# Class tokens' first layers in products over 128 rows and paired products over 64 rows, with the bias added by VectorE

## The diff under test

The 192 features are split 128 + 64 rather than 96 + 96. The first weights are stored as 128 rows x 768 columns, and the last 64 rows in two halves: columns 0 to 383 on partitions 0 to 63, columns 384 to 767 on partitions 64 to 127. The class tokens' last 64 features are normalised twice, side by side, so that their transpose has them on both row halves. The columns are in two banks of 384 each. The bias comes as broadcast rows, which VectorE adds while it moves PSUM to SBUF; gelu then reads and writes SBUF, 768 columns at once. The v products over 128 rows now stand ahead of the last two transposes. Two of VectorE's memsets go.

```diff
-            a1_rows = a1_w.rearrange("a (k r) f -> a r k f", k=2)
             for a in range(NE):
-                sp.dma_start(a1[0:EH, a, :, :], a1_rows[a]).then_inc(a1_in, 16)
-            sp.dma_start(a1[EH:EH + 1, :, 0, :], a1_b.rearrange("(o a) f -> o a f", o=1)).then_inc(a1_in, 16)
+                sp.dma_start(a1[:, a, 0:F], a1_w[a, 0:P, :]).then_inc(a1_in, 16)
+            for side, (f0, f1) in enumerate(HALVES):
+                sp.dma_start(a1[side * ER:(side + 1) * ER, :, F:F + FH],
+                             a1_w[:, P:E, f0:f1].rearrange("a r f -> r a f")).then_inc(a1_in, 16)
+            for u in range(NU_E):
+                sp.dma_start(b1u[2 * B * u:2 * B * (u + 1), :], a1_b[u:u + 1, :].broadcast_to([2 * B, F])).then_inc(a1_in, 16)
...
             def hidden_u(j):
-                cols = slice(*HALVES[j])
-                for k in range(2):
-                    rows = EH + 1 - k
-                    for u in range(NU_E):
-                        tok = slice(2 * B * u, 2 * B * (u + 1))
-                        last = nc.tensor.matmul(bank[HU_BANK[j]][tok, 0:cols.stop - cols.start], x2T[0:rows, k, tok],
-                                                a1[0:rows, u, k, cols], start=(k == 0), stop=(k == 1))
-                last.then_inc(hu_ps, 1)
+                for u in range(NU_E):
+                    tok = slice(2 * B * u, 2 * B * (u + 1))
+                    nc.tensor.matmul(bank[HU_BANK[j]][tok, 0:FH], x2T[:, 0, tok], a1[:, u, j * FH:(j + 1) * FH],
+                                     start=True, stop=False)
+            def hidden_u_rest():
+                for u in range(NU_E):
+                    tok = slice(2 * B * u, 2 * B * (u + 1))
+                    for j in range(2):
+                        rows = slice(j * ER, (j + 1) * ER)
+                        last = nc.tensor.matmul(bank[HU_BANK[j]][tok, 0:FH], x2T[rows, 1, tok], a1[rows, u, F:F + FH],
+                                                start=False, stop=True)
+                        if u == NU_E - 1:
+                            last.then_inc(hu_ps, 1)
...
             hidden_u(1)
+            hidden_u_rest()
+            hidden_v(0)
+            hidden_v(1)
             transpose_ln2(3)
             transpose_ln2(4)
-            hidden_v(0)
-            hidden_v(1)
+            hidden_v_rest()
...
-            pe.wait_ge(hu_ready, 2)
+            pe.wait_ge(hu_ready, 1)
             transpose_hidden(hu, T, HU_BANK, huT_ps)
...
-            for dst, rows, banks, done, ready in ((hu, T, HU_BANK, hu_ps, hu_ready),
-                                                  (hv, 2 * PPAD, HV_BANK, hv_ps, hv_ready)):
-                for j, (a, b) in enumerate(HALVES):
-                    act.wait_ge(done, j + 1)
-                    nc.scalar.activation(dst[0:rows, a:b], bank[banks[j]][0:rows, 0:b - a], ACT.Gelu) \
-                        .then_inc(ready, 1)
+            act.wait_ge(hub_ready, 2)
+            nc.scalar.activation(hu[0:T, :], hu[0:T, :], ACT.Gelu).then_inc(hu_ready, 1)
+            act.wait_ge(hvb_ready, 2)
+            nc.scalar.activation(hv[:, :], hv[:, :], ACT.Gelu).then_inc(hv_ready, 1)
...
+            def normalise_class(g):
+                dve.wait_ge(rs_ready, len(GROUPS1) + g + 1)
+                sides = dict(scalar1=mv[0:T, 1, CLS, 0:1], scalar2=rs[0:T, 1, CLS:CLS + 1], op0=ALU.subtract, op1=ALU.mult)
+                nc.vector.tensor_scalar(xn2[0:T, CLS, 0:P], h1[0:T, CLS, 0:P], **sides).then_inc(xn2_ready, 1)
+                nc.vector.tensor_scalar(xn2[0:T, CLS, P:EW].rearrange("p (s f) -> p s f", s=2),
+                                        h1[0:T, CLS, P:E].rearrange("p (o f) -> p o f", o=1).broadcast_to([T, 2, ER]),
+                                        **sides).then_inc(xn2c_ready, 1)
+            def add_bias_u(j):
+                dve.wait_ge(hu_ps, j + 1)
+                cols = slice(*HALVES[j])
+                nc.vector.tensor_tensor(hu[0:T, cols], bank[HU_BANK[j]][0:T, 0:FH], b1u[:, cols], ALU.add).then_inc(hub_ready, 1)
...
             split_tokens(3)
+            add_bias_u(0)
             split_tokens(4)
+            add_bias_u(1)
+            add_bias_v(0)
+            add_bias_v(1)
             dve.wait_ge(ge_ready, 1)
```

More of the change, by code:

```diff
@@ L67 @@
 EPS_RMS, EPS_LN = 1e-4, 1e-5
-HALVES = ((512, F), (0, 512))
+FH = F // 2
+HALVES = ((0, FH), (FH, F))
 NP = 6
@@ L73 @@
 NSUM = C * G + 1
-EARLY, MASKS, PMASKS = 11, 17, 12
+EARLY, MASKS, PMASKS = 11, 15, 12
 POOLED = (1, 3)
@@ L111, in vit_tower @@
         w2 = sb("w2", [128, M, E])
-        a1 = sb("a1", [EH + 1, NE, 2, F])
+        a1 = sb("a1", [P, NE, F + FH])
+        b1u = sb("b1u", [T, F])
+        b1v = sb("b1v", [P, F])
         a2 = sb("a2", [128, NE, M, E])
@@ L115, in vit_tower @@
         b2v = sb("b2v", [T, E])
-        gw = sb("gw", [EH, 2, NCLS, 2])
+        gw = sb("gw", [P, 2, NCLS, 2])
         ident = sb("ident", [128, 128])
@@ L181, in vit_tower @@
         xn2 = z_buf
-        x2T = sb("x2T", [EH + 1, 2, T])
+        x2T = sb("x2T", [P, 2, T])
         x2_hi, x2_lo = (h[:, 0:2 * (NTOK - T)].rearrange("r (k n) -> r k n", k=2) for h in (nT_hi, nT_lo))
@@ L194, in vit_tower @@
         yu_sb = y_sq
-        x2P = sb("x2P", [EH + 1, 2, 2, PPAD])
+        x2P = sb("x2P", [P, 2, 2, PPAD])
         hc = sb("hc", [T, 2, E])
@@ L225, in vit_tower @@
          ve_ready, xn_ready, q_ready, kd_ready, max_ready, sub_ready, sum_ready, inv_ready, ov_ready,
-         h1_ready, xn2_ready, x2l_ready, gate_step, hc_ready, eT_ready, yu_ready, part_ready, cls_ready, res_ready) = sems(
+         h1_ready, xn2_ready, x2l_ready, gate_step, xn2c_ready, hub_ready, hvb_ready, hc_ready, eT_ready, yu_ready, part_ready, cls_ready, res_ready) = sems(
             "masks xr_ready xtd_ready mask_step pick_ready ms1_ready y_ready ss_ready eps_ready stat_ready mv_ready "
             "ve_ready xn_ready q_ready kd_ready max_ready sub_ready sum_ready inv_ready ov_ready "
-            "h1_ready xn2_ready x2l_ready gate_step hc_ready eT_ready yu_ready part_ready cls_ready res_ready")
+            "h1_ready xn2_ready x2l_ready gate_step xn2c_ready hub_ready hvb_ready hc_ready eT_ready yu_ready part_ready cls_ready res_ready")
         (sq_ready, xta_ready, pz_ready, xn2x_ready, ms2_ready, xnT_ready, w1_high, k_ready, e_ready, pT_ready, kp_ready, oa_ready,
@@ L280, in _ @@
                     sp.dma_start(wo[2 * D * s:2 * D * (s + 1), p, :], wo_rows[s, p]).then_inc(wo_in, 16)
-            for k in range(2):
-                sp.dma_start(gw[:, k, :, :], g_w[:, k * EH:(k + 1) * EH, :].rearrange("i r g -> r i g")) \
-                    .then_inc(gw_in, 16)
-            a1_rows = a1_w.rearrange("a (k r) f -> a r k f", k=2)
+            for k, (r0, r1) in enumerate(((0, P), (P, E))):
+                sp.dma_start(gw[0:r1 - r0, k, :, :], g_w[:, r0:r1, :].rearrange("i r g -> r i g")).then_inc(gw_in, 16)
             for a in range(NE):
-                sp.dma_start(a1[0:EH, a, :, :], a1_rows[a]).then_inc(a1_in, 16)
-            sp.dma_start(a1[EH:EH + 1, :, 0, :], a1_b.rearrange("(o a) f -> o a f", o=1)).then_inc(a1_in, 16)
+                sp.dma_start(a1[:, a, 0:F], a1_w[a, 0:P, :]).then_inc(a1_in, 16)
[4 more added lines that the diff above has]
+                sp.dma_start(b1u[2 * B * u:2 * B * (u + 1), :], a1_b[u:u + 1, :].broadcast_to([2 * B, F])).then_inc(a1_in, 16)
+            for v in range(2):
+                sp.dma_start(b1v[PPAD * v:PPAD * (v + 1), :],
+                             a1_b[NU_E + v:NU_E + v + 1, :].broadcast_to([PPAD, F])).then_inc(a1_in, 16)
             for u in range(NU_E):
@@ L660, in transpose_ln2 @@
                 if i == 2:
+                    pe.wait_ge(x2T_ready, 1)
                     pe.wait_ge(x2P_ready, 2)
@@ L664, in transpose_ln2 @@
                 order = to_nb[:] if t == CLS else ident[0:ROWS[t], 0:ROWS[t]]
-                width = EH if t == CLS else P
                 for k in range(2):
-                    if i >= 1 and k == 1:
+                    if k == 1 and i == 0:
+                        pe.wait_ge(xn2c_ready, 1)
+                    elif k == 1:
                         pe.wait_ge(twice_ready, i)
-                    last = nc.tensor.transpose(bank[LN2_BANK[i % 2]][0:width, k * ROWS[t]:(k + 1) * ROWS[t]],
-                                               xn2[0:ROWS[t], t, k * width:(k + 1) * width], order)
+                    last = nc.tensor.transpose(bank[LN2_BANK[i % 2]][:, k * ROWS[t]:(k + 1) * ROWS[t]],
+                                               xn2[0:ROWS[t], t, k * P:(k + 1) * P], order)
@@ L683, in hidden_u @@
-                last.then_inc(hu_ps, 1)
-            def hidden_v(j):
[L687 to L694, removed]
+                for u in range(NU_E):
+                    tok = slice(2 * B * u, 2 * B * (u + 1))
+                    nc.tensor.matmul(bank[HU_BANK[j]][tok, 0:FH], x2T[:, 0, tok], a1[:, u, j * FH:(j + 1) * FH],
+                                     start=True, stop=False)
```

(41 more changed lines are left out.)

## The computation

```python
cls_tokens = x[:, :NCLS]          # 16 x 6 x 192
patch_tokens = x[:, NCLS:]        # 16 x 30 x 192
patch_out = _gelu(patch_tokens @ moe0_W1 + moe0_b1) @ moe0_W2 + moe0_b2
for i in range(NCLS):
    tok = cls_tokens[:, i]
    eouts = [_gelu(tok @ A1_W[a] + A1_b[a]) @ A2_W[c] + A2_b[c] for a, c in PAIRS[i]]
    out = jnp.stack(eouts, axis=-1)
    gate = jax.nn.softmax(tok @ G_W[i], axis=-1)
    ...
```

## Where the time went without the edit

| what | value |
|---|---|
| median of 3 runs | 96.17 us (96.1 to 96.45) |
| profiled execution, its own time | 96.25 us |
| span of its trace | 94.5 us |
| TensorE matmul busy | 83.7 us (89%) |
| VectorE busy | 60.6 us (64%) |
| ScalarE busy | 46.7 us (49%) |
| GpSimd busy | 35.1 us (37%) |
| granted TensorE clock | full speed in all 40 slices |

### Its profile

One profiled execution on the slowest core, in us unless ns is written; L12 is line 12 of the kernel. 1 busy time (PEld: TensorE's weight loads), 2 busy tenths in 40 slices (PEclk: granted clock), 3 DMA queues, 4 the chain that ended last, 5 costly groups with the idle time before them and its releaser, 6 DMA issues.

```text
span 94.5 us, 1839 instructions
## 1 busy us (share of the span) xinstructions
PE 83.7 (89%) x616; PEld 68.5 (72%) x616; DVE 60.6 (64%) x184; ACT 46.7 (49%) x123; POOL 35.1 (37%) x69
## 2 busy tenths in 40 slices
PE   3967998988999979969999796989999999999960
PEld 3955977978984858749999775953436677699940
DVE  3834699998669947997998636798981340132310
ACT  0366415999275731598999973024792345000000
POOL 6903980542752100378788880235600000000000
PEclk9999999999999999999999999999999999999999
DMA  0687886108628999999999700000000000001211
GB/s 7 159 246 246 218 218 152 47 0 243 117 41 153 269 247 249 238 212 240 342 326 326 236 9 0 0 0 0 0 10 0 0 0 0 7 0 41 64 46 36
DMA packets 12983, 11.21 MB, mean 119 GB/s; under 512 B 4969, under 2 KB 10921, under 8 KB 12974
## 3 DMA queue, kind: packets, MB, share of 16 engines
q1 hardware_dynamic: 12534, 10.65, 44.8%
q10 hardware_dynamic: 440, 0.45, 1.5%
HBM read 10.65 MB, written 0.44 MB: 117 GB/s over the span
## 4 chain that ended last, share of the span: by engine, by line
PE 47%; DVE 17%; POOL 12%; issue 7%; DMA 6%; ACT 5%; ACTq 2%; POOLq 0%; DVEq 0%
PE bank L783 8%; DMA x_buf<-in_x_dram 6%; PE bank L467 5%; POOL w_lo L404 4%; PE bank L714 4%; DVE xr_buf L1136 4%; PE bank L653 4%; POOL p_sb L412 3%; PE bank L691 3%; DVE ss L998 3%; PE bank L718 3%; POOL h L395 3%; DVE xr_buf L987 3%; ACT xT_buf L808 2%; PE bank L764 2%
## 5 line engine op out<-in xcount | busy, mean ns | idle before, releaser
L467 PE MATMUL bank<-wp_g,xT_buf 128*128 128x192 f32 (+2 forms) x60 | 12.6, 357 | 0.0
L467 PEld LDWEIGHTS bank<-wp_g,xT_buf 128*128 128x128 f32 (+2 forms) x60 | 10.5, 198 | 0.0
L412 POOL TENSOR_TENSOR p_sb<-s_sub,e_inv 108x288 f32<-108x288 f32 x8 | 5.4, 671 | 10.4 <-DVE e_inv L1171 10.4
L371 POOL TENSOR_TENSOR rs<-ve,neg_half 128x2 f32<-128x2 f32 (+1 forms) x6 | 3.9, 656 | 13.1 <-DVE ve L1080 7.2
L578 PE MATMUL bank<-k_bd,xr_buf 112*108 112x72 f32 x64 | 7.3, 260 | 1.3 <-DVE xr_buf L1136 0.8
L578 PEld LDWEIGHTS bank<-k_bd,xr_buf 112*108 112x108 f32 x64 | 6.6, 174 | 2.4 <-DVE xr_buf L1136 1.7
L783 PE MATMUL bank<-w,x_buf 128*128 128x192 f32 (+1 forms) x48 | 8.1, 326 | 0.0
L783 PEld LDWEIGHTS bank<-w,x_buf 128*128 128x128 f32 (+1 forms) x48 | 7.8, 183 | 0.0
L808 ACT ACTIVATE xT_buf<-bank,g_sb 128x144 f32<-128x144 f32 x16 | 5.0, 378 | 5.8 <-PE bank L456 5.8
L622 PE MATMUL bank<-pT,kp 100*96 100x108 f32 x64 | 7.3, 256 | 0.0
L439 PE MATMUL bank<-ident 128*128 128x128 f32 x24 | 5.6, 423 | 1.5 <-POOL ident L316 1.5
(11 more groups left out here) (155 smaller groups left out, 189.6 us busy)
## 6 DMA issues: line engine op xcount, KB each, us to landing
a<-in_L_ffn_A_W_dram SPq DMA_DIRECT2D x10, 576.0 KB, 10.3
x_buf<-in_x_dram SPq DMA_DIRECT2D x9, 144.0 KB
wp_g<-in_L_tok_Wp_dram SPq DMA_DIRECT2D x2, 288.0 KB, 5.5
w<-in_L_ffn_moe_W_dram SPq DMA_DIRECT2D x1, 576.0 KB, 8.3
x_buf<-in_x_dram ACTq DMA_DIRECT2D x3, 144.0 KB
x_buf<-in_L_ffn_moe_W_dram SPq DMA_DIRECT2D x1, 384.0 KB, 3.5
x_buf<-in_L_ffn_moe_W_dram SPq DMA_DIRECT2D x2, 192.0 KB, 4.0
oT_buf<-in_L_attn_w_qkv_dram SPq DMA_DIRECT2D x1, 192.0 KB, 5.3
```

What stands on the lines that cost most here:

```text
L412: nc.gpsimd.tensor_tensor(p_sb[:, u % RING, :, 0:N], e_sb[:, u % RING, :, :], e_inv[:, u % RING, :].rearrange("p (k o) -> p k o", o=1) .br ...
L467: last = nc.tensor.matmul(bank[EMB_BANK[t]][0:ROWS[t], 0:E], xT[:, kt, OFF[t]:OFF[t] + ROWS[t]], wp_g[:, (kt % 2) * C + kt // 2, :], start ...
```

## On the chip

The edit cost 1.2% of the run time.

The first comparison had four executions of each kernel: 97.82 us (median, 96.63 to 99.2) against 96.31 us (96.1 to 96.54), ratio 1.0118, 95% interval 1.006 to 1.0175. Medians here are of all executions of a kernel, but the ratios leave out those more than 1.5% above its fastest one, as some executions come out some per cent longer whatever the kernel. The forecast was 95.9 us with a range of 95.3 to 96.6 us.

The account below looks back on a forecast made before the run. TensorE was taken as the limit for most of 62 to 70 us, the patch layer's start setting the end. That start moves from 70.22 to 69.9 us, 0.3 us gained: 95.9 us, range 95.3 to 96.6.

Parts of the forecast that it names:

- 0.9 to 1.0 us less on TensorE: Class tokens' first layers: 2 x 0.70 us saved, less about 0.2 to 0.25 us for each of two switches.
- most of this not arrive: Patch tokens' first layer would start at 69.9 against 70.22 us, because the last two patch tiles' transposes come later.
- 0.3 us left over: Gain at the start of the patch tokens' first layer: 69.9 us against 70.22 before.
- 69.9: Patch layer's start in us: 67.6 + 0.44 + 0.38 + 0.42 + 0.55 + 0.40, and 0.1 for hand-overs.
- 67.6: Time in us of the last two patch tiles' transposes, behind both full v sweeps; 66.58 before.
- four at 0.70: Each sweep of 384 columns costs 0.70 us, by the v row's 1536 columns in 2.81 us.
- each switch between the shapes: TensorE changing between 128-row and 64-row products loses about 0.2 to 0.25 us each time, judged from the projection.
- The rival of the forecast: Row halves overlap badly, last two sweeps cost 0.6 us more each, transposes at 68.4, time 96.7 us; slower by over 0.5%: 0.19.
- Its other part, a start 0.2 us later: Rival's second term: the class tile's split normalisation delays the start by 0.2 us.
- VectorE's longer chain and the later gelus: Behind the last subtraction: biases, gate and gelus are wanted only from about 72 us on and have slack.

Follow-up runs that it names:

- its two variants: Changed kernel with one unused buffer of 1,536 bytes per partition: 0.9952 of the kernel before; changed kernel with first bias addition behind last subtraction: 0.9948.
- the first set: First four follow-up kernels, together on one chip beside 35 executions of the kernel before; the changed kernel unaltered there: 96.88 against 96.86 us, ratio 0.9995.

## Review

### Why the forecast was wrong

**The main cause of the measured 1.2%: the start of the execution, not the change.** In the first comparison (four executions each, 97.82 against 96.31 us) the changed kernel's trace had the second image piece 0.97 us later and was 1.50 us late when the attention's output layer began, ahead of every changed product. Of these 1.50 us, 0.97 us are the piece's landing, and 0.54 us came on TensorE between the third and the fourth of the image's six pieces, where ten of TensorE's products took 1.22 and 1.54 us and not 0.72 and 0.84 us. The other executions have no trace. One of them, 98.06 us, had a mean TensorE clock of 0.965, one, 99.2 us, a mean clock of 0.962, and the fastest, 96.63 us at full clock, is close to the kernel before. The same kernel measured again, twelve executions each time, came to 0.9995 (0.9954 to 1.0035) and 1.0001 (0.9965 to 1.0038) of the kernel before, and in one of its traces the output layer began at 58.70 us with a span of 94.5 us. The kernel before, compared with itself, gave 1.0011 (0.9974 to 1.0048), and its trace began that layer at 59.88 us, with a span of 95.9 us. So the change makes no difference that these runs can measure in the whole time; the late start can befall either program.

That the changed program makes a late start a little more frequent is not excluded by eight traces, but the times show no sign of it: of the later executions with a mean clock of at least 0.99, 7 of 48 of the kernel before (its version with two buffers moved included) took 97.0 us or more, and 5 of 25 of the changed kernel and its two variants. The buffers' addresses, moved by 1,536 bytes, are not needed for a late start either: the kernel before had the piece at 9.31 us at its own addresses, and the changed kernel at 9.39 us with the addresses of before restored and at 8.61 us without.

**What failed in the forecast's number and range.** It took everything ahead of the changed stretch, 58 us of it, as fixed at the one trace of before, and so put the spread of the start at nothing without giving a reason; its range, 95.3 to 96.6 us around 95.9, was made of terms inside the stretch. In its place the traces showed a start of the output layer anywhere from 58.48 to 59.98 us with the clock not lowered, and the unaltered kernel before ran from 95.95 to 97.57 us in 18 executions of one set with a mean clock of at least 0.99. The forecast of 95.9 us itself, 0.3% faster, is neither borne out nor refuted by the later ratios, whose intervals reach 0.4% to either side.

**Where the stretch of the change went right.** The forecast had the sweeps (passes over 384 columns for all experts of a kind) fall from four to three for each kind of expert, pairs of 64-row products overlapping, and 0.9 to 1.0 us less on TensorE. They do overlap: 0.79 us for two halves where one sweep over 128 rows takes 0.78 (u), 0.81 where it takes 0.72 (v). The class tokens' first layers kept TensorE busy for 1.07 + 1.92 + 2.81 = 5.80 us before and for 0.85 + 0.85 + 0.86 + 1.51 + 0.88 = 4.95 us after: 0.85 us less, a little under the forecast. It also had most of this not arrive, since the last patch tiles' transposes now stand behind the v products and VectorE's order puts a bias addition between the two subtractions. That is what happens: TensorE, which went straight from the v products to the patch layer before, now waits 0.81 us there. With the bias addition moved behind the subtraction alone, the wait was 0.35 us and the stretch 0.47 us shorter.

**The terms that were mis-sized.** Forecast was 0.3 us left over, measured 0.14 us (11.74 to 11.60 us from output layer to patch layer). From the last transposes to the patch layer it reckoned 69.9 - 67.6 = 2.3 us, and 71.58 - 69.33 = 2.25 us were measured. The missing part lies before: less the 1.50 us of lag, the transposes came at 67.83 us, not 67.6. Some 0.09 us of it is the later start of the second u sweep (66.32 - 1.50 = 64.82 us against 64.73), and 0.14 us the sweeps: 0.78, 0.79 and 1.44 us, 3.01 together, where 67.6 leaves them 67.6 - 64.73 = 2.87 us, four at 0.70 and a hand-over. The forecast had itself priced each switch between the shapes at 0.2 to 0.25 us, and one switch stands ahead of these transposes; it was taken off the gain but left out of the 67.6. Counted there, it would have given the sum about 67.8 and 0.1 us left over. That would have agreed partly by luck, since the price falls elsewhere: two u halves cost only 0.01 us more than a full sweep, while a full u sweep took 0.78 us rather than 0.70.

**The rival of the forecast,** badly overlapping row halves with a time of 96.7 us, had the right side of the first comparison for a reason that did not occur. Its other part, a start 0.2 us later, did: less the lag, the first u product came 0.19 us later (64.86 - 1.50 = 63.36 us against 63.17). But the split normalisation did not cause it, as the class tile's transposes began 3.46 us after the output layer against 3.49 before; they and the gate's products took 0.47 and 0.60 us rather than 0.34 and 0.51.

**What had slack as forecast:** VectorE's longer chain and the later gelus. From the start of the patch layer to the end it is 24.2 us after and 24.3 before. The 0.67 MB more that is read from HBM (11.32 against 10.65 MB) shows no price either: from the q projection to the output layer it is 59.98 - 28.77 = 31.21 us after and 58.48 - 27.28 = 31.20 us before.

### What to carry to other kernels

Compare two traces first at a point ahead of the change: a lag that is already there can't be the change's, and the interval from such a point onward repeated to 0.02 us, where the whole time of twelve executions had an interval of 0.4% (0.4 us) to either side, too wide for the 0.14 us sought. A range needs a term for the spread of the part that nobody touches, above all when the kernel begins with loads that the first products wait for. Compare the durations of the same early products too, not only the granted clock that the profile prints. And when products are moved ahead of transposes, follow the transposes: here 0.81 of the 0.85 us saved on TensorE came back as a wait for copies that started later.

### What the runs showed that was not expected

- The landing of the same image piece, issued by the same instructions at the same time, moved between traces: ScalarE read it from 8.41 to 9.72 us. What decides this was not found. Either value occurred with either program, and the late one with the image buffer at either address.
- TensorE's first products ran at half the speed of later ones for a stretch that differed between executions, and the profile's granted clock reads 1.00 all the while. Six products of 96x96 took 1.22 us and eight of 128x192 took 2.82 us; in the one trace whose granted clock fell to 0.50, they took 1.17 and 2.82 us there; and fast ones took 0.66 to 0.72 us and 1.49 us. So these products very likely ran at the lower of the clock's two levels (1.2 and 2.4 GHz), also in the trace of before whose page shows full speed in all 40 slices. In two traces the products on the first image piece were fast already (six in 0.69 us), in two those on the third piece (0.72 and 0.75 us), in four only later ones.
- The Trainium skill, page TensorE: Matmul & The Clock Gate, section Part 1: The HAM clock gate, names the same two levels and says that the number of products that run at the lower one at the start of a kernel varies from run to run; the traces agree, as of the unaltered kernel before one had the products on the third piece in 0.72 us and the other in 1.22 us.
- The four traces with these late fast products are the four in which the piece landed late. Whether the landing keeps the products slow or both have another cause is not shown. But the speed of these products explains why the latest landing did not give the latest output layer: at 9.38 us the third piece's ten products took 1.22 and 1.54 us and the layer began at 59.98 us, at 9.72 us they took 1.22 and 1.18 us and it began at 59.94 us.
- TensorE's granted clock fell early in one trace: 0.54 of full on the mean between 14.6 and 22.0 us, full before and after. Its products had been fast from the first image piece on, as they were in the kernel before with two buffers moved, whose clock did not fall. Ahead of the fall TensorE had the same 54 matmul records in both, busy for 8.51 and 8.54 of 14.6 us, so these figures do not tell the two apart. The output layer began at 61.81 us, against 58.70 us with the piece as early and the clock not lowered: 3.1 us.
- Nor did the clock's fall belong to the change: 17 of the 35 executions of the kernel before in the first set had a mean clock under 0.99, from 96.67 to 110.79 us.
